# Two one-hot pieces of the row list per half step, and moving the first heavy transposes into the light loop

**Profile.** The page is one execution under the profiler, slowest core; times in us unless marked ns, Lnnn a source line. Parts: engine busy times, 40 slices in busy tenths (PEclk is TensorE's granted clock), DMA queues, the critical chain, the costliest instruction groups (busy, mean ns, idle before and its releaser), DMA issues.

```text
span 911.9 us, 15239 instructions; the slowest of 8 cores (906.1 to 911.9 us)
## 1 busy us (share of the span) xinstructions
PE 746.0 (82%) x4600; PEld 372.5 (41%) x4674; DVE 505.1 (55%) x1361; ACT 418.1 (46%) x800; POOL 88.4 (10%) x144
## 2 busy tenths in 40 slices
PE   0726478989999999799578877679889999999995
PEld 0713244545555554444233333234344444444442
DVE  3326868778778879799869998885410111000010
ACT  1123147768887877677656665454024300133000
POOL 7021000002000000000101111110220000100001
PEclk9999799999999999999879999889979999999998
DMA  8999994259999999700513666443495011300113
GB/s 157 168 205 188 240 174 128 94 165 115 113 107 105 111 110 109 104 24 25 174 35 139 199 228 220 142 172 132 158 268 193 1 24 24 47 0 1 24 23 47
DMA packets 41841, 106.98 MB, mean 117 GB/s; under 512 B 5537, under 2 KB 5793, under 8 KB 41762
## 3 DMA queue, kind: packets, MB, share of 16 engines
q0 software_dynamic: 25440, 61.09, 43.5%
q1 hardware_dynamic: 16130, 44.90, 13.7%
q10 hardware_dynamic: 192, 0.02, 0.0%
HBM read 112.53 MB, written 48.23 MB: 176 GB/s over the span
## 4 chain that ended last, share of the span: by engine, by line
PE 61%; issue 12%; DVE 11%; DMA 8%; ACT 5%; POOL 1%; another core or an unknown queue 1%; DVEq 1%; ACTq 0%; POOLq 0%; SPq 0%
PE pX L1394 6%; PE pCR L1394 6%; PE pVA L1217 6%; PE pVB L1219 6%; PE pX L1259 5%; PE pCR L1259 5%; DMA WVb<-WV 5%; PE pVB L1410 3%; PE pCB L1410 3%; PE pCA L1409 3%; PE pVA L1409 3%; ACT ob L527 3%; DMA d_h<-ob 2%; PE pCR L1335 1%; DVE p1s L668 1%
## 5 line engine op out<-in xcount | busy, mean ns | idle before, releaser
L1219 PE MATMUL pVB<-WVb,hT 128*128 128x512 bf16 x256 | 99.5, 389 | 0.5 <-issue 0.3
L1217 PE MATMUL pVA<-WVb,hT 128*128 128x512 bf16 x252 | 98.3, 390 | 0.4 <-DVE big L1008 0.3
L1259 PE MATMUL pX<-OWb,ob 128*128 128x512 bf16 x256 | 61.8, 385 | 15.2 <-DVE OWb L905 14.6
L1394 PE MATMUL pX<-OWb,x 128*128 128x512 bf16 x248 | 61.2, 386 | 2.4 <-DVE OWb L1144 2.0
L1154 DVE TENSOR_TENSOR h<-pVA,Rb 128x512 f32<-128x512 f32 x4 | 2.8, 692 | 109.0 <-PE pVB L1412 109.0
L1394 PE MATMUL pCR<-OWb,x 128*128 128x512 bf16 x252 | 61.1, 385 | 0.2
L1259 PE MATMUL pCR<-OWb,ob 128*128 128x512 bf16 x256 | 60.5, 379 | 0.0
L656 ACT ACTIVATE WVb<-pX,hcol 128x512 bf16<-128x512 f32 x16 | 11.0, 687 | 100.2 <-PE pX L1394 100.2
L527 ACT ACTIVATE ob<-pX,bvF 128x128 bf16<-128x128 f32 x128 | 36.6, 368 | 26.1 <-PE pX L1245 26.1
L1259 PEld LDWEIGHTS pX<-OWb,ob 128*128 128x128 bf16 x256 | 25.1, 99 | 46.3 <-issue 17.2
L380 POOL TENSOR_SCALAR n2g<-n2c 128x1 f32<-128x1 f32 x32 | 7.0, 218 | 373.8 <-ACT big L542 218.1
(11 more groups left out here) (339 smaller groups left out, 1788.5 us busy)
## 6 DMA issues: line engine op xcount, KB each, us to landing
x<-x_in SPq DMA_DIRECT2D x32, 512.0 KB, 12.5
d_hw<-hw POOLq DMA_DIRECT2D x8, 2048.0 KB, 87.2
y<-x SPq DMA_DIRECT2D x32, 512.0 KB, 3.3
x<-d_hw POOLq DMA_DIRECT2D x8, 2048.0 KB, 15.9
x<-wmod POOLq DMA_DIRECT2D x24, 512.0 KB, 52.5
d_h<-ob SPq DMA_DIRECT2D x20, 256.0 KB, 3.1
WVb<-WV POOLq DMA_DIRECT2D x4, 512.0 KB, 44.6
OWb<-OW POOLq DMA_DIRECT2D x4, 512.0 KB, 71.0
```

The lines of the kernel that those rows point to most:

```text
L1217: e.matmul(T["pVA"], T["hT"][:, j * 128:(j + 1) * 128], T["WVb"][:, j * 1024: j * 1024 + 512], start=(j == 0), stop=(j == 7))
L1219: m = e.matmul(T["pVB"], T["hT"][:, j * 128:(j + 1) * 128], T["WVb"][:, j * 1024 + 512: (j + 1) * 1024], start=(j == 0), stop=(j == 7))
L1259: m = e.matmul(T[bank], T["outT"][:, j * 128:(j + 1) * 128], T["OWb"][:, j * 1024 + half * 512: j * 1024 + half * 512 + 512], start=(j == ...
L1394: m = e.matmul(T["w1ps"][b % 2], T["v_hw1b"][:, at: at + 128], T["hTg"][j][:, s * 512:(s + 1) * 512], start=(s == 0), stop=(s == 7))
```

**Old kernel.**

| | before |
|---|---|
| measured time, median of 3 | 912.23 us (911.28 to 912.41) |
| the profiled execution, its own time | 913.48 us |
| its span on the slowest core | 911.9 us (cores 906.1 to 911.9) |
| mean granted TensorE clock of the cores | 0.959 to 0.963 of full speed |
| PE busy | 746.0 us, 82% |
| DVE busy | 505.1 us, 55% |
| ACT busy | 418.1 us, 46% |
| POOL busy | 88.4 us, 10% |

**Reference program.**

```python
# per batch element: x is 4096 x 1024
h = layernorm(x) * (1 + ca) + sa
x = x + ga * attention(h)                 # 16 heads, running sums over the rows
h = layernorm(x) * (1 + cb) + sb
light = gelu(rms_norm(h) @ lw1 + lb1) @ lw2 + lb2      # hidden 512, all 4096 rows
scores = coor_descent(h @ routing_token)               # 50 iterations
idx = top_k(scores, 1024)                              # the heavy rows
heavy[idx] = gelu(rms_norm(h[idx]) @ hw1 + hb1) @ hw2 + hb2   # hidden 4096
out = x + gb * (light + heavy)
```

**Modification.** The 16 one-hot pieces are taken two per half step, in steps 20 to 23 of the light loop, where they were one per half step in steps 20 to 27. The list is finished in the second half of step 24, where it was in step 28. The transposes of gathered tiles 0 to 3 (PE) and their scaled copies (DVE) stand in steps 27 to 30 of the light loop, where they stood behind it. PE's wait for the last light addition moves from ahead of the transposes to ahead of `heavy_w2`. Arithmetic, loads and stores are the same.

```diff
@@ -792,6 +792,9 @@
 SLOT_POPS = 2
 DIG_SLOT = -(-(3 * NITER - PRE_POPS) // (4 * SLOT_POPS))
 NSTEP = 3 * NITER
+HEAVY_AT = 27
+ROUTE_DVE = {k: 1 for k in range(12)} | {k: 2 for k in range(12, 20)} | {21: 1}
+ROUTE_PE = {k: 1 for k in range(1, 11)} | {k: 2 for k in range(13, 21)}
 
 
 def dve_program(e, T, S, nc):
@@ -1102,6 +1105,18 @@
         for _ in range(k):
             next(routing)
 
+    def route(slot, steps):
+        for _ in range(ROUTE_DVE.get(slot, 0)):
+            assert not steps
+            next(routing)
+
+    def stage_heavy(n):
+        j, t = n // 4, n % 4
+        e.wait_ge(S["h_tp"], n + 1)
+        e.tensor_tensor(T["hTg"][j].rearrange("p (k n) -> p k n", k=8)[:, :, t * 128:(t + 1) * 128],
+                        T["tps"][n % 2].rearrange("p (k n) -> p k n", k=8),
+                        T["hgc"].unsqueeze(2).to_broadcast([128, 8, 128]), ALU.mult).then_inc(S["h_hT"], 1)
+
     e.wait_ge(S["lw1"], 16)
     e.wait_ge(S["lg"], 16)
     for s in range(8):
@@ -1126,24 +1141,15 @@
         pop(SLOT_POPS)
         e.tensor_tensor(xc[:, 512:1024], xc[:, 512:1024], pb, ALU.add).then_inc(S["l_xo"], 1)
         pop(SLOT_POPS)
-        if DIG_SLOT <= c < DIG_SLOT + 16:
-            next(routing, None)
+        route(2 * (c - DIG_SLOT), steps)
         if c + 10 < NCH:
             second_scale(c + 10)
             pop(SLOT_POPS)
             second_shift(c + 10)
             pop(SLOT_POPS)
-        if DIG_SLOT <= c < DIG_SLOT + 16:
-            assert not steps
-            next(routing, None)
-
-    def stage_heavy(j):
-        for t in range(4):
-            n = 4 * j + t
-            e.wait_ge(S["h_tp"], n + 1)
-            e.tensor_tensor(T["hTg"][j].rearrange("p (k n) -> p k n", k=8)[:, :, t * 128:(t + 1) * 128],
-                            T["tps"][n % 2].rearrange("p (k n) -> p k n", k=8),
-                            T["hgc"].unsqueeze(2).to_broadcast([128, 8, 128]), ALU.mult).then_inc(S["h_hT"], 1)
+        route(2 * (c - DIG_SLOT) + 1, steps)
+        if HEAVY_AT <= c < HEAVY_AT + 4:
+            stage_heavy(c - HEAVY_AT)
 
     def heavy_out(n):
         pa, pb = T["w2ps"][n % 2]
@@ -1154,8 +1160,8 @@
         e.tensor_tensor(hf[:, 0:512], pa, T["GBb2"][:, 0:512], ALU.mult)
         e.tensor_tensor(hf[:, 512:1024], pb, T["GBb2"][:, 512:1024], ALU.mult).then_inc(S["h_ev"], 1)
 
-    stage_heavy(0)
-    stage_heavy(1)
+    for n in range(4, NG):
+        stage_heavy(n)
     for n in range(NG):
         heavy_out(n)
 
@@ -1350,6 +1356,16 @@
         e.matmul(pa, T["ones1b"], T["lb2gb"][:, 0:512], start=False, stop=True)
         e.matmul(pb, T["ones1b"], T["lb2gb"][:, 512:1024], start=False, stop=True).then_inc(S["l_w2"], 1)
 
+    def heavy_transpose(n):
+        if n == 0:
+            e.wait_ge(S["l_hT"], NCH)
+        e.wait_ge(S[f"hg{n % 4}"], 16 * (n // 4 + 1))
+        if n >= 2:
+            e.wait_ge(S["h_hT"], n - 1)
+        for j in range(8):
+            m = e.transpose(T["tps"][n % 2][:, j * 128:(j + 1) * 128], T["hl"][n % 4][:, j * 128:(j + 1) * 128], T["idb"])
+        m.then_inc(S["h_tp"], 1)
+
     routing = routing_pe(e, T, S)
     for n in range(4):
         light_transpose(n)
@@ -1368,20 +1384,14 @@
             e.wait_ge(S["lwf"], 12)
             e.wait_ge(S["lb2g"], 1)
         light_w2(c)
-        if DIG_SLOT < c <= DIG_SLOT + 5 or DIG_SLOT + 7 <= c <= DIG_SLOT + 14:
-            next(routing, None)
+        for _ in range(ROUTE_PE.get(2 * (c - DIG_SLOT), 0)):
+            next(routing)
         if g + 1 < NGRP:
             light_w1(g + 1, t)
-        if DIG_SLOT <= c < DIG_SLOT + 5 or DIG_SLOT + 6 <= c < DIG_SLOT + 14:
-            next(routing, None)
-
-    def heavy_transpose(n):
-        e.wait_ge(S[f"hg{n % 4}"], 16 * (n // 4 + 1))
-        if n >= 2:
-            e.wait_ge(S["h_hT"], n - 1)
-        for j in range(8):
-            m = e.transpose(T["tps"][n % 2][:, j * 128:(j + 1) * 128], T["hl"][n % 4][:, j * 128:(j + 1) * 128], T["idb"])
-        m.then_inc(S["h_tp"], 1)
+        for _ in range(ROUTE_PE.get(2 * (c - DIG_SLOT) + 1, 0)):
+            next(routing)
+        if HEAVY_AT <= c < HEAVY_AT + 4:
+            heavy_transpose(c - HEAVY_AT)
 
     def heavy_w1(j, b):
         k = 32 * j + b
@@ -1411,15 +1421,13 @@
         e.matmul(pa, T["ones1b"], T["hb2b"][:, 0:512], start=False, stop=True)
         e.matmul(pb, T["ones1b"], T["hb2b"][:, 512:1024], start=False, stop=True).then_inc(S["h_w2"], 1)
 
-    e.wait_ge(S["l_xo"], NCH)
-    e.wait_ge(S["hb2"], 16)
-    for n in range(4):
-        heavy_transpose(n)
     e.wait_ge(S["h_hT"], 4)
     for b in range(32):
         heavy_w1(0, b)
     for n in range(4, NG):
         heavy_transpose(n)
+    e.wait_ge(S["l_xo"], NCH)
+    e.wait_ge(S["hb2"], 16)
     for n in range(4):
         heavy_w2(n)
     e.wait_ge(S["h_hT"], 8)
```

**Estimate beforehand.** PE was taken to set the pace at the light loop's end, then run short of work. Saving 7.9 us of gap and 2.6 us of slow clock, less 0.9 us for doubled pieces, gives 9.6 us: 902.6 us, between 900.0 and 906.0.

**Effect.** Change in run time: -1.2%.

The kernel takes 901.26 us (median of 4, 899.39 to 902.39), beside 911.75 us before (median of 4, 909.03 to 912.41). The ratio is 0.9883, with a 95% interval of 0.9866 to 0.9899: 10.7 us less, between 9.2 and 12.2. Measured and predicted time (902.6 us, 900.0 to 906.0) lie 1.3 us apart.

A forecast was written before the change was run, and what follows sets the result against it.

The forecast's parts named there:

- the net of the two: Between light loop and heavy part: PE's 10.2 us gap goes, three transposes add 2.3 us, so heavy blocks start 7.9 us earlier.
- two heavy blocks that ran slowly behind the gap: First two heavy blocks: 3.19 and 2.89 us at a fallen clock, later ones 1.73; closing the gap saves 2.6 us.
- The cost of the doubled pieces: Steps 20 to 23: PE waits for the second of each pair, some 0.3 us in three or four places, 0.9 us lost.
- The price of a transpose in the loop: Steps 28 to 30: three transposes, 0.61 us each and about 0.75 with their start, lengthen the steps.
- The copies hid: Light loop: the copies of gathered tiles, 1.2 us each, hide under light_w2 of 2.4 us.
- Gathers as forecast: List ready near 632.5 us, behind step 24's addition; even at 10.2 us from list to second tile landed, tiles are there.
- the 14 us forecast: From the list, ready near 632.5 us, to the first transpose in step 27: 14 us ahead.
- all loads of `hw2` issued earlier: The loads of hw2 are all issued earlier and only shift, the last landing long before 727 us.
- The feared way to slower: Doubled pieces drop PE to the low clock, gathers slowed by hw2 loads stall steps 27 to 30: 13 us, 916 us; slower 0.02.

**Why the prediction was right, and where its terms were off.**

**The main cause.** The gain is the closed gap of TensorE between the light loop and the heavy part. From the start of the last light addition to the first heavy block it took 10.53 us before and -0.13 us after (medians of eight cores): 10.66 us saved. In that gap TensorE had waited for the addition, for a gather, and for four pairs of transpose and copy. Three transposes in the loop give 1.29 us back. The prediction put the net of the two at 7.9 us, and it measured 9.37 us.

**What of it needs what.** By the same medians the 10.66 us are 2.83 us of waiting for gathers, which the early list alone took away (10.53 to 7.70), 5.94 us of transposes and copies moved into the loop (7.70 to 1.76), and 1.89 us of waiting for the last addition (1.76 to -0.13). The timed runs say the same. With the early list alone, and transposes, copies and the wait behind the loop, the kernel took 909.45 us: 2.6 us gained of 10.7. With all of the change but the wait for the last addition, which stayed ahead of the first heavy block, it took 904.34 us, and the trace shows that block 1.9 us later. The greatest part, the step from a gain of 2.6 us to one of 8.4 us, came from moving the transposes and copies into the loop, and the slow first blocks went with it (61.18 us to heavy_w2 with the early list alone, 58.92 with the transposes moved). Transposes in the loop at steps 27 to 30 with the late list weren't tried, since the list came only in step 28.

**The clock.** The prediction took 2.6 us from two heavy blocks that ran slowly behind the gap. That step holds: from the first heavy block to heavy_w2 it took 61.27 us before and 58.91 after, 2.36 us less. With spare matmuls in the gap of the old kernel, and the DMA engines as busy, the granted clock was 1.00 in place of 0.61, the same stretch took 58.91 us, and the kernel 910.83 us in place of 912.8 us. Behind the gap the clock was 0.50, its level of 1.2 GHz; in the changed kernel it is 1.00, 2.4 GHz. The Trainium skill says in "TensorE: Matmul & The Clock Gate", Part 1, that the throttled level is the default, activity releases it, and 512-column matmuls then start 215.7 ns apart instead of 426.7. The trace agrees: a block of eight takes 1.73 us at 1.00, and the first one behind the old gap took 3.37 us on five cores, at 0.50, and 3.01 us on one whose clock rose within it (on the other two a matmul is missing from the record).

**The cost of the doubled pieces: right, but only one side of the account.** The prediction charged 0.9 us for TensorE waiting for the second of two one-hot pieces, some 0.3 us in three or four places. So it came. In steps 20, 21, 22 and 23 the second pair of matmuls once starts 0.30 to 0.34 us behind the first, on every core, where a pair whose matrix is ready starts 0.06 us behind it. Steps 20 to 22 each grew by some 0.3 us; in step 23 the delay fell into a wait for the light gelu that was there before (0.62 us on the slowest core). From addition 20 to addition 24 it took 0.87 us more (22.13 to 23.00). What the prediction put at nothing is the other side: TensorE has six pieces fewer in steps 24 to 27 (two are left in step 24, where there were eight), and they shrank by 0.94 us (18.66 to 17.72); step 25, for one, went from 4.42 to 4.09 us. The net is 0.07 us in favour, not 0.9 us against.

**The price of a transpose in the loop: mis-sized.** The prediction put it at 0.75 us each, worked out from a row that says 0.61. The additions of steps 28 to 31 moved apart by 1.29 us for three transposes, 0.43 us each. In a stream what counts is the distance of starts (648.20 to 648.66 us in the changed kernel), and the row's duration contains the pipeline's end. The copies hid, as forecast: the fourth ended 0.26 us ahead of the first heavy block.

**Gathers as forecast, loads in part.** The list came at 632.1 us in the trace after, the gathers started at 633.5 us, and the first transpose in the loop stood 11.1 us behind its gather's start. No transpose in the loop waited. From list to first transpose it was 12.5 us, not the 14 us forecast, as the steps between had become shorter, and still enough: the second tile had landed 8.2 us behind the list. The prediction had all loads of `hw2` issued earlier. Counted from the first heavy block, only two were: by the medians of eight cores the last was issued 15.0 us behind that block, where it had been 2.5 us, since the loads also wait for stores of the light loop. It cost nothing: that load landed near 681 us, long before heavy_w2, and from heavy_w2 to the last heavy result it took 172.92 us in both kernels.

**The feared way to slower did not come.** The prediction's rival had TensorE fall to the low clock between the doubled pieces and stand behind the gathers. From 613.5 us to the end of the loop the granted clock is 1.00 on all eight cores of the changed kernel, and no transpose there waits.

The sum, by the traces: 9.37 us net gap, 2.36 us clock, 0.07 us pieces, together 11.8 us where the prediction had 9.6 us and the timed runs 10.7 us (9.2 to 12.2). The forecast time lies 1.3 us from the measured one and was closer than its terms, which were 2.2 us short together: 1.5 us in the net gap and 1.0 us in the pieces, less 0.2 us too much for the clock. That nearness is in part luck, as the timed runs show less than the traces. Why the traces show 0.5 to 1.6 us more than the timed runs, in the three experiments as well (3.1, 10.0 and 3.2 against 2.6, 8.4 and 2.2 us), stays open; each lies within its interval or at its edge.

**What to carry to other kernels.**

Where two stages meet, read from the last row of the one to the first row of the other on the engine that sets the pace: that distance, 10.5 us here, is the prize, and what lies in it tells which instructions must move ahead of it. Moving the producer earlier is often only the permit: here it brought 2.6 us alone, and the transposes and copies that then fitted into the loop most of the rest. When work moves from some steps to others, count both the steps that grow and those that shrink: 0.87 and 0.94 us here. Price small pieces in a busy stream by the distance of starts, not by the printed duration, look for short waits the same way (0.3 us here in rows that print none), and add the rows that run slowly behind a gap to what the gap costs.

**What the runs showed of the hardware.**

- The same wait of 1.86 us had two outcomes. Followed by 512-column matmuls (the wait for the last addition put back), the next blocks ran at 1.00, 1.73 us apart, on all eight cores. Followed by transposes with further waits of 0.6 and 1.6 us (the early list alone), the second transpose already took 1.06 us and the first heavy block 3.37 us. A single wait's length did not tell. The two kernels differ ahead of the wait as well, by the transposes in the loop, so which of the two decided is not shown.
- With transposes in place but matmuls between them (the filled gap), the clock stayed at 1.00 although waits of 0.35 to 0.51 us were left on one core, and of 1.17 and 1.29 us on another.
- A wait that brings the low clock is left in both kernels: TensorE waits 2.3 us for the first one-hot matrix in step 20, and behind it 512-column matmuls start 0.43 us apart instead of 0.22 (611.21 and 611.63 us in the changed kernel), at a granted clock of 0.52 from 609.8 to 613.2 us.
- In the dense heavy matmuls of the changed kernel (660 to 710 and 715 to 880 us of the profiled execution) the granted clock is 1.00 on all eight cores, and eight matmuls take 1.73 us. The Trainium skill, in "TensorE: Matmul & The Clock Gate", Part 1, tells to budget 1.95 GHz once three cores of a die run dense matmuls; here the measurement differs, and it decides.
- A gather of 128 rows landed 4.2 to 7.5 us after its start, and GpSimd started four of them 1.25 to 1.37 us apart.
